# Adjacency pairs built a tile ahead of the first graph layer, x and edge tables fetched earlier

### Which function is being tuned?

```python
def rgcn_gate_layer(x, row, col, edge_type, basis, att, gate_w, root, bias):
    w = jnp.einsum('rb,bio->rio', att, basis)          # 2 relations, 30 bases of 512x512
    x_j = x[col]
    msgs = []
    for r in range(2):
        gate = jax.nn.sigmoid(x_j @ gate_w[r, :, 0])
        msgs.append(gate[:, None] * x_j @ w[r])
    msg = jnp.where((edge_type == 0)[:, None], msgs[0], msgs[1])
    agg = jax.ops.segment_sum(msg, row, num_segments=x.shape[0])
    return agg + x @ root + bias

h = jnp.maximum(_layernorm(x), 0.0)
h = jnp.maximum(rgcn_gate_layer(h, ..., basis1, att1, ...), 0.0)
x = x + rgcn_gate_layer(h, ..., basis2, att2, ...)
h = jnp.maximum(_layernorm(x), 0.0)
x = x + _L1_gnn_ref(h, ...)   # two graph convolutions with edge weights
x = x + _L2_gnn_ref(...)      # three SAGE layers
x = x + _L3_gnn_ref(...)      # attention over the edges, 4 heads
```

### What does the change do?

Pairs 0 to 4 move among the last basis products, after product 42 and every fourth one behind it, so the basis products of the second half take other PSUM banks than the pairs. In tile t TensorE then makes the pairs of tile t + 1, and the tenth tile makes none. VectorE runs its one-hots two pairs further ahead, so that the builds of pairs 5t + 7 to 5t + 11 stand among the root and relation terms of tile t. The ACT copies of the combined weights are cut in halves. GpSimd loads the edge table of a tile after the third scatter of the next tile, instead of after that tile's last one. The load of x moves from the SP queue, before basis 16, to the ACT queue at the start, and the square root of its variance from diagonal 20 to 14. Loads of second-layer bases start at product 20 and come every fourth product instead of at 30 and every third.

The diff, cut: `pair`, `store_pair` and `empty_pair` only move up in the text, and the store of the layer's result is awaited once more before a later load.

```diff
--- before.py
+++ after.py
@@ -94,11 +94,13 @@
     return 0 if t == 0 else min(EC, 16 * t + LATE)
 
 
-SUMS_FIRST = 6
+SUMS_FIRST = 8
 SUMS_PER_TILE = 3
 SUMS_EARLY = SUMS_FIRST + 5 * SUMS_PER_TILE
 SUMS_PAIRED = SUMS_FIRST + NT * SUMS_PER_TILE
-SUMS_AT = 30
+SUMS_AT = 20
+SUMS_EVERY = 4
+PAIR_AT = 42
 
 
 def build(nc, a, out):
@@ -437,17 +439,15 @@
             for n in range(NBAS):
                 kh, m = divmod(n, BASES)
                 j, q = divmod(m, 2)
-                if n == 16:
-                    move(first_x, a["x"].rearrange("(t p) f -> p t f", p=P), first_x_in)
                 if n >= 4:
                     sp.wait_ge(basis_used, n - 3)
                 x0 = 2048 * kh + 1024 * q
                 sp.dma_start(basis_ring[:, n % 4],
                              a["L0_gnn_basis1"].rearrange("(j b) i f -> j (b i f)", b=2)[j].rearrange("(p x) -> p x", p=128)[:, x0:x0 + 1024]
                              ).then_inc(basis_in[n % 4], 16)
-                if n >= SUMS_AT and (n - SUMS_AT) % 3 == 0:
-                    load_basis2((n - SUMS_AT) // 3)
-            for n in range((NBAS - SUMS_AT) // 3, SUMS_PAIRED):
+                if n >= SUMS_AT and (n - SUMS_AT) % SUMS_EVERY == 0:
+                    load_basis2((n - SUMS_AT) // SUMS_EVERY)
+            for n in range((NBAS - SUMS_AT) // SUMS_EVERY, SUMS_PAIRED):
                 load_basis2(n)
 
             general = overflowed(sp)
@@ -634,8 +635,8 @@
                 for c in range(columns_before(t), columns_before(t + 1)):
                     pool.indirect_dma_start(table_d, bass.IndirectOffsetOnAxis(slot[:, c:c + 1], 0), rec[:, c, :], None,
                                             bounds_check=last_slot, oob_is_err=False).then_inc(scattered[t], 16)
-                if t:
-                    load_table(t - 1)
+                    if t and c == columns_before(t) + 2:
+                        load_table(t - 1)
             load_table(NT - 1)
             for l in LAYERS:
                 wait_tiles(pool, NT * (l + 1))
...
+            for n in range(NBAS):
+                kh, m = divmod(n, BASES)
+                j, q = divmod(m, 2)
+                if n == BASES:
+                    pe.wait_ge(rec_ready, 1)
+                    pe.wait_ge(slots_ready, 1)
+                if n == BASES + 1:
+                    pe.wait_ge(combined_act, 1)
+                pe.wait_ge(basis_in[n % 4], 16 * (n // 4 + 1))
+                pe.wait_ge(diag_ready, n // 2 + 1)
+                for c in range(2):
+                    bank = (2 * q if kh == 0 else 4 * (1 - q)) + c
+                    last = pe.matmul(ps[:, bank, :], lhsT=diag[:, n // 2 % 4, :], rhs=basis_ring[:, n % 4, 512 * c:512 * (c + 1)],
+                                     start=(j == 0), stop=(j == BASES // 2 - 1))
+                last.then_inc(basis_used, 1)
+                if n == 1:
+                    spread_firsts()
+                    turn_fields()
+                if n == 3:
+                    carry_ranks()
+                if n == 9:
+                    sum_faults()
+                if n == 11:
+                    turn_places()
+                if n >= PAIR_AT and (n - PAIR_AT) % 4 == 0:
+                    pair((n - PAIR_AT) // 4)
...
@@ -847,28 +853,31 @@
+            pe.wait_ge(combined_act, 4)
+            pe.wait_ge(combined_dve, 2)
             transpose_tile(RGCN0, 0)
-            pe.wait_ge(combined_act, 2)
-            pe.wait_ge(combined_dve, 1)
-            pair(0)
             low, up = (0, 1), (2, 3)
             for t in range(NT):
+
+                def next_pair(i):
+
+                    if t + 1 < NT:
+                        pair(5 * t + 5 + i)
+
                 if t + 1 < NT:
                     transpose_tile(RGCN0, t + 1)
                 pe.wait_ge(hT_ready, t + 1)
                 gate_product(RGCN0, t)
                 z_product(RGCN0, t, 0)
-                pair(5 * t + 1)
+                next_pair(0)
                 z_product(RGCN0, t, 1, low)
-                pair(5 * t + 2)
+                next_pair(1)
                 z_product(RGCN0, t, 1, up)
-                pair(5 * t + 3)
+                next_pair(2)
                 self_product(RGCN0, t, low)
-                pair(5 * t + 4)
+                next_pair(3)
                 self_product(RGCN0, t, up)
-                if t + 1 < NT:
-                    pair(5 * t + 5)
+                next_pair(4)
 
             pe.wait_ge(pair_act, PAIRS)
             pe.wait_ge(split_done, splits_before(RGCN1))
@@ -988,6 +997,9 @@
 
         @block.scalar
         def _(act):
+            x_rows = a["x"].rearrange("(t p) f -> p t f", p=P)
+            act.dma_start(first_x[0:MOST_ROWS], x_rows[0:MOST_ROWS]).then_inc(first_x_in, 16)
+            act.dma_start(first_x[MOST_ROWS:P], x_rows[MOST_ROWS:P]).then_inc(first_x_in, 16)
             act.wait_ge(const_ready, 6)
             act.wait_ge(att_in, 32)
             for b in range(2):
@@ -1015,18 +1046,23 @@
                     gather_fields()
                 if d == 18:
                     act.wait_ge(basis_used, BASES)
-                    for r in range(2):
-                        last = act.activation(wts[0:64, r], ps[64 * r:64 * r + 64, 0:4, :], ACT.Copy)
-                    last.then_inc(combined_act, 1)
-                if d == 20:
+                    for q in range(2):
+                        for r in range(2):
+                            last = act.activation(wts[0:64, r, 2 * q:2 * q + 2], ps[64 * r:64 * r + 64, 2 * q:2 * q + 2, :], ACT.Copy)
+                        last.then_inc(combined_act, 1)
+                if d == 14:
                     act.wait_ge(first_var, 1)
                     act.activation(first_mv[:, :, 2], first_mv[:, :, 1], ACT.Sqrt, bias=eps[0:P, :]).then_inc(first_std, 1)
+                if d >= 25 and d % 2 == 1:
+                    empty_pair((d - 25) // 2)
                 for r in range(2):
                     last = act.activation(diag[:, d % 4, 64 * r:64 * r + 64], ident_pair, ACT.Copy,
                                           scale=att_pair[:, d % (BASES // 2), r:r + 1])
                 last.then_inc(diag_ready, 1)
+            empty_pair(3)
             act.wait_ge(basis_used, NBAS)
-            act.activation(wts[64:128, 0], ps[0:64, 4:8, :], ACT.Copy).then_inc(combined_act, 1)
+            for q in range(2):
+                act.activation(wts[64:128, 0, 2 * q:2 * q + 2], ps[0:64, 4 - 4 * q:6 - 4 * q, :], ACT.Copy).then_inc(combined_act, 1)
 
             def copy_hT(l, t):
                 g = NT * l + t
...
+            empty_pair(4)
             copy_hT(RGCN0, 0)
             for t in range(NT):
-                empty_pair(5 * t)
+                if t:
+                    empty_pair(5 * t + 4)
                 if t + 1 < NT:
                     copy_hT(RGCN0, t + 1)
                 open_gates(RGCN0, t)
                 if t == 6:
                     act.wait_ge(basis2_used, SUMS_EARLY)
                 high_part(RGCN0, t, 0)
-                empty_pair(5 * t + 1)
-                empty_pair(5 * t + 2)
+                if t + 1 < NT:
+                    empty_pair(5 * t + 5)
+                    empty_pair(5 * t + 6)
                 high_part(RGCN0, t, 1)
-                empty_pair(5 * t + 3)
-                empty_pair(5 * t + 4)
+                if t + 1 < NT:
+                    empty_pair(5 * t + 7)
+                    empty_pair(5 * t + 8)
             store_pair(PAIRS - 1)
             general = overflowed(act)
             with act.If(general != 0):
@@ -1277,7 +1298,7 @@
             dve.wait_ge(h_ready, NT)
             dve.wait_ge(att_in, 32)
             dve.wait_ge(weights_in, 16 * loads_before(RGCN1))
-            for n in range(SUMS_FIRST):
+            for n in range(SUMS_FIRST - 4):
                 sum_basis2(n)
             dve.tensor_copy(iota2, iota_c[:, :].unsqueeze(2).broadcast_to([128, 128, 2]))
 
@@ -1345,21 +1366,42 @@
                 else:
                     dve.tensor_tensor(selfs[0:P, t], bank, bias[0:P, l % 2, :], ALU.add).then_inc(zvec_out, 1)
 
-            for t in range(NT):
-                split_edges(t)
-                for i in range(NT // 2):
-                    heat(NT // 2 * t + i)
-                    if t == 0 and i == 1:
-                        dve.wait_ge(basis_used, NBAS)
-                        dve.tensor_copy(wts[64:128, 1], ps[64:128, 4:8, :]).then_inc(combined_dve, 1)
-                    if i % 2 == 0:
-                        sum_basis2(SUMS_FIRST + SUMS_PER_TILE * t + i // 2)
-                    if i == 1:
-                        low_part(RGCN0, t, 0)
-                    if i == 3:
-                        low_part(RGCN0, t, 1)
-                    if i == 4:
-                        self_term(RGCN0, t)
+            split_edges(0)
+            heat(0)
+            heat(1)
+            for m in range(2, 6):
+                sum_basis2(SUMS_FIRST - 6 + m)
+                if m == 5:
+                    split_edges(1)
```

(75 more changed lines are left out.)

### Where does the old version spend its time?

How to read it: one execution, slowest core, us unless ns; L and a number is a source line. 1 busy time by engine, 2 the same in 40 slices (tenths; PEclk the granted TensorE clock), 3 DMA queues, 4 the chain that set the end, 5 groups by cost and what they waited for, 6 DMA issues and landing times.

```text
span 1776.4 us, 14398 instructions
## 1 busy us (share of the span) xinstructions
PE 1511.0 (85%) x5660; PEld 894.3 (50%) x5660; DVE 794.8 (45%) x1139; ACT 392.1 (22%) x589; POOL 298.8 (17%) x303
## 2 busy tenths in 40 slices
PE   6688777786997999979999999999999985955566
PEld 2234444443774447734444444456465464625565
DVE  8163777875673113322111154122122163069997
ACT  1122232322222112211001100100101100119875
POOL 2788788200000001100000011000000021000000
PEclk9899898998998999989999999999999996678999
DMA  8996333333231003370300234510010037220111
GB/s 213 231 319 208 96 91 69 99 93 110 94 132 36 0 1 118 87 164 1 124 0 1 67 97 99 105 55 0 0 54 1 1 106 177 78 78 30 44 44 30
DMA packets 58135, 148.98 MB, mean 84 GB/s; under 512 B 18009, under 2 KB 29611, under 8 KB 57046
## 3 DMA queue, kind: packets, MB, share of 16 engines
q1 hardware_dynamic: 26571, 91.75, 17.5%
q0 software_dynamic: 18480, 46.71, 10.5%
q10 hardware_dynamic: 13000, 9.38, 2.0%
HBM read 118.37 MB, written 26.11 MB: 81 GB/s over the span
## 4 chain that ended last, share of the span: by engine, by line
PE 67%; DVE 15%; DMA 9%; ACT 4%; issue 4%; POOL 0%; SPq 0%; DVEq 0%; ACTq 0%; POOLq 0%
PE ps L755 30%; PE ps L838 11%; PE ps L831 10%; PE ps L844 5%; DMA arena<-in_L_gnn_basis 4%; PE ps L728 3%; DVE arena L1545 2%; PE ps L749 2%; DVE arena L1601 2%; DVE arena L1255 2%; DMA arena<-x_resid 2%; DMA conv_in<-arena 1%; ACT arena L1157 1%; ACT arena L1158 1%; DVE arena L1323 1%
## 5 line engine op out<-in xcount | busy, mean ns | idle before, releaser
L755 PE MATMUL ps<-arena 128*125 128x512 f32 x1360 | 621.0, 608 | 16.5 <-DVE arena L1343 10.2
L755 PEld LDWEIGHTS ps<-arena 128*125 128x125 f32 x1360 | 252.7, 192 | 305.4 <-issue 286.9
L635 POOL DMA_INDIRECT edge_table<-arena x160 | 217.0, 1356 | 84.1 <-issue 83.8
L838 PE MATMUL ps<-z_rel,wide 125*125 125x512 f32 x800 | 190.4, 401 | 13.5 <-DMA gate_w<-in_L_gnn_gate_w 11.4
L838 PEld LDWEIGHTS ps<-z_rel,wide 125*125 125x125 f32 x800 | 151.2, 189 | 53.5 <-DMA gate_w<-in_L_gnn_gate_w 12.2
L831 PE MATMUL ps<-arena 125*125 125x512 f32 x400 | 172.0, 592 | 0.0
L983 PE MATMUL ps<-arena 125*125 125x129 f32 x800 | 106.4, 294 | 63.7 <-DVE arena L1601 59.1
L844 PE MATMUL ps<-z_sage,counts 125*125 125x512 f32 x600 | 141.7, 396 | 12.3 <-DVE arena L1446 7.5
L728 PE MATMUL ps<-arena 128*128 128x512 f32 x240 | 117.4, 642 | 35.4 <-DMA arena<-in_L_gnn_basis 25.3
L1255 DVE SCALAR_TENSOR_TENSOR arena<-arena,att 128x1024 f32<-128x1024 f32 x116 | 142.7, 1278 | 7.3 <-DMA arena<-in_L_gnn_basis 7.1
L1036 ACT ACTIVATE arena<-ps 128x500 f32<-128x500 f32 x80 | 46.4, 588 | 413.1 <-PE ps L749 413.1
(11 more groups left out here) (181 smaller groups left out, 1356.0 us busy)
## 6 DMA issues: line engine op xcount, KB each, us to landing
arena<-in_L_gnn_basis SPq DMA_DIRECT2D x120, 512.0 KB, 5.1
x_resid<-arena POOLq DMA_DIRECT2D x30, 250.0 KB, 2.7
arena<-gat_rows SPq DMA_DIRECT2D x12, 625.0 KB, 5.3
adj_weight<-arena ACTq DMA_DIRECT2D x50, 122.1 KB
counts<-adj_count POOLq DMA_DIRECT2D x1, 6103.5 KB, 35.2
arena<-adj_weight SPq DMA_DIRECT2D x2, 2929.7 KB
arena<-x_resid POOLq DMA_DIRECT2D x20, 250.0 KB, 3.2
arena<-in_L_gnn_W POOLq DMA_DIRECT2D x4, 1024.0 KB, 7.7
```

Source lines behind the costliest of these rows:

```text
L635: pool.indirect_dma_start(table_d, bass.IndirectOffsetOnAxis(slot[:, c:c + 1], 0), rec[:, c, :], None, bounds_check=last_slot, oob_is_err= ...
L755: last = pe.matmul(bank, lhsT=hT_tile(g)[:, k, :], rhs=w(k), start=(k == 0), stop=(k == KT - 1))
L838: last = pe.matmul(bank, lhsT=wide[0:P, g % 2, k, r, :], rhs=z_rel[0:P, k, r, s, :], start=(k == 0 and r == 0 and s == 0), stop=(k == NT - ...
```

### What were the times without the change?

| what | before |
|---|---|
| time, median of three (lowest to highest) | 1780.98 us (1778.6 to 1781.35) |
| the profiled execution's own time | 1778.11 us |
| its span | 1776.4 us |
| TensorE, VectorE, ACT, GpSimd busy, share of the span | 85%, 45%, 22%, 17% |
| mean granted TensorE clock | 0.936 |
| 0 to 100 us: TensorE, VectorE busy; DMA share | 66.97 us, 43.04 us; 0.88 |
| 200 to 300 us: TensorE, VectorE, ACT busy | 75.65 us, 79.56 us, 27.04 us |
| 160 to 432 us: TensorE, VectorE busy; DMA share | 211.51 us, 205.07 us; 0.34 |
| 432 us to the end: TensorE busy of 1344.4 us | 1180.26 us |

### What happened to the run time?

New time over old: 0.9671, so faster.

The changed kernel takes 1724.51 us (median; 1720.33 to 1726.84), against 1781.16 us before in the same runs: a ratio of 0.9671 with a 95% interval of 0.9633 to 0.9709, so 3.3% faster. The forecast was 1726 us. The sum came out, but two of its terms did not, and a part of the gain lies in a place for which it had no term.

A forecast was written before the change was run, and what follows sets the result against it. The prediction took VectorE's work as the limit of the first RGCN layer's tiles, behind load-bound basis products. Gains of 45 us (tiles), 7 us (last tile) and 3 us (start) made 55 us, so 1726 us, range 1708 to 1746.

The forecast's parts named there:

- The main cause: First RGCN layer: TensorE and VectorE wait for each other; pairs built a tile ahead nearly end VectorE's 5 us wait per tile.
- VectorE's work as the floor of a tile: First RGCN layer: VectorE limits each tile to 22.5 us instead of 27.5, saving 9 x 5.0 = 45 us.
- The last tile: Tenth tile of the first layer: no pairs left on TensorE, so 15.4 us becomes about 8, saving 7 us.
- The start: Basis products: sooner x returns 10 us of TensorE's 14.85 us load wait, less 7 us for five pairs: 3 us.
- The feared way out: Late first one-hots hold five pairs 6 us each among basis products, tiles stay 27.5 us: 1796 us; chance of slower 0.03.
- What follows the layer is unchanged: Everything behind the first RGCN layer: the same work, only starting sooner, with no gain of its own in the sum.
- 45 + 7 + 3 = 55 us: Whole kernel: gains from nine tile steps, the last tile and the basis products, giving 1726 us.

### Why was the prediction right, and where it was right by luck?

**The main cause holds.** The prediction said that TensorE and VectorE waited for each other inside each tile of the first layer, and that pairs built a tile ahead would take these waits away. Before, VectorE waited 50.4 us in that layer for relation terms that stand behind TensorE's work (the prediction called them root terms, but the tile is `z_rel`), and TensorE 57.3 us for one-hots. After, these are 11.7 and 27.8 us, and the layer ends 41.7 us sooner, of 54.6 us in all. With x, the edge tables and the adjacency load moved as in the change but pairs and one-hots in their old order, the kernel took 1758.37 us, the tiles 27.5 us each as before, and TensorE waited the same 57.3 us. So of the 3.3% gained, 2.2 points (ratio 0.9892 against 0.9671) are there only with the new order. The earlier loads of second-layer bases and the halved copies come with it and were not tried apart.

**VectorE's work as the floor of a tile: right, but not the only limit.** The prediction took 22.5 us a tile for all nine steps, from VectorE's busy time, a gain of 45 us. The first five steps took 22.1 us; the next three took 29.1, 29.2 and 24.1, and the mean was 23.95, a gain of 9 x 3.6 = 32 us. The step that failed is that VectorE alone would set the pace. GpSimd scatters 16 columns of edges for each tile, and at 1.6 us of work and 0.3 us between two of them (170 to 270 us) this is 30.4 us a tile, more than VectorE's 22. The head start that the tables had was used up after five tiles; then VectorE waited 18.4 us for three tables. With a quarter of the scatters left out the waits vanished, the tiles took 21.8 us, and the kernel 1707.84 us.

**The last tile: right.** Forecast 7 us for a tenth tile without pairs; from its first low part to the next weight load it took 390.22 - 382.77 = 7.5 us instead of 15.4, a gain of 7.9.

**The start: next to nothing instead of 3 us.** The prediction took 10 us back from a wait of 14.85 us for x, less 7 us for pairs among the products. The pairs were sized well: one takes 1.36 us there (115.99 to 117.35), five 6.8. The wait was not: it did not vanish but moved to the front, where the first product starts at 18.94 us instead of 9.94, and all waits of the products together fell by 2.7 us, from 35.4 to 32.7. The products themselves ran 5.2 us shorter (117.4 to 112.2), at a granted clock of 0.98 instead of 0.90 in the first 100 us, which the prediction had no term for. In sum the first low part came 1.6 us sooner in the changed kernel's profile, 4.75 us sooner with the new loads but the old order of pairs, and 2.5 to 3.3 us later than before in the changed kernel with fewer scatters or with the adjacency load ahead again (at 171.29 and 172.07 us). With DMA 88% to 92% busy in the first 100 us, another queue moves bytes in time and does not make room for them. The Trainium skill says the same (DMA: Bandwidth & Descriptors, Issuing engines are not separate DMA queues): transfers started by different engines run on the same 16 DMA engines and interleave; the trace agrees with these 9 us.

The early x had a price elsewhere, too: the edge weights landed 10.8 us after their issue instead of 3.5, and the scatters began at 54.58 us instead of 47.62. As the scatters later set the pace, up to these 7 us may have come back as waits for tables; this is an estimate, and no run keeps the edges ahead of x.

**The feared way out did not come.** The prediction's strongest case against itself was that first pairs come late and hold the basis products, 6 us each. In the changed kernel TensorE waits for no one-hot among the products. With the tables loaded late again it waited once, 7.23 us.

**"What follows the layer is unchanged": wrong, and worth 10 to 14 us.** The diff also made the 6 MB adjacency load wait until the second layer's result was stored. The prediction passed over this line. Before, the last 250 KB store took 26.09 us to land behind that load, and VectorE, which needs the stored tile's space, waited 27.0 us; TensorE stood still for 10.2 of them. After, the stores landed in 3.4 us, the aggregation that needs the adjacency, though its load started later, had 0.0 us of idle time before it, and the step to the third layer's aggregation was 11.4 us shorter. Without that one line the changed kernel took 1734.22 us, with the wait back at 27.4 us.

So 45 + 7 + 3 = 55 us was forecast and 54.6 us of span measured, but as about 32 + 8 + 2 in the forecast's places, less 1.4 us between the weight load and the aggregation, and 14 us behind it. The missed limit and the missed line nearly cancelled: that the total came out was luck.

### What carries over to other kernels?

When two engines that wait for each other are unlinked, work out the pace of every engine that feeds them, also of one that looks idle or early: compare its time per tile with the new tile, not with the old one. Read each added wait in a diff as well: a wait that keeps a big load behind a small store can be worth more than a moved product, and the trace shows it as a store with a landing time far above its sisters'. A load moved to another queue in a stretch where the DMA engines are full moves the wait, not the end, and delays what else is fetched there.

### What did the runs show of the hardware?

GpSimd's scatters slow down beside some of VectorE's work. The same indirect scatter, by shapes on GpSimd (count, busy us, mean ns, idle before): in the changed kernel from 61 to 73 us, with VectorE idle, and from 170 to 270 us, with VectorE busy 94.70 of 100 us:

```profile
L636 POOL DMA_INDIRECT edge_table<-arena x9 | 10.7, 1190 | 2.7 <-issue 2.7
```

```profile
L636 POOL DMA_INDIRECT edge_table<-arena x52 | 83.0, 1596 | 15.9 <-issue 15.9
```

In the kernel before, with VectorE busy 79.49 us in the same stretch:

```profile
L635 POOL DMA_INDIRECT edge_table<-arena x56 | 80.5, 1437 | 17.1 <-issue 17.1
```

So a scatter takes 1.19 us beside an idle VectorE and 1.60 us beside a busy one, and a VectorE that waits less slows the very tables it then waits for. The timelines of the changed kernel also tell operations apart. A sum of second-layer bases on VectorE, a scatter beside it, and one while VectorE waits for a table:

```profile
285.61 2.47 DVE L1276 SCALAR_TENSOR_TENSOR arena<-arena,att 128x1024 f32<-128x1024 f32 x2
285.80 2.15 POOL L636 DMA_INDIRECT edge_table<-arena  x1 [0.30 <-issue]
294.63 1.19 POOL L636 DMA_INDIRECT edge_table<-arena  x1 [0.30 <-issue]
```

From 54 to 342 us, 39 scatters beside no instruction of VectorE took 1.18 to 1.20 us; 21 inside such sums took 1.87 us in the mean (1.49 to 2.16), 23 inside one-hot builds 1.49 (1.21 to 1.57), and three inside statistics of x 1.19 to 1.28. These are coincidences in one trace; no run changes one operation alone. The Trainium skill (SBUF — State Buffer, Who interferes with whom) says that GpSimd and VectorE share a pair of SBUF ports which some VectorE operations hold for a whole instruction. The direction agrees; by which rule each of these operations slows a scatter is not shown.

A small store behind a large load lands late although it comes from another queue: 26.09 us for 250 KB behind 6 MB, and 26.47 us with that order put back into the changed kernel, against 3.4 us with no such load ahead.
